# Query and key rows laid out channel by channel, by eight transfers a step, with the maximum rows after them

### Which function is being tuned?

```python
qw = to_win(q) * scale
kw = to_win(k)
attn = jax.nn.softmax(jnp.einsum('whnd,whmd->whnm', qw, kw), axis=-1)
o = jnp.einsum('whnm,whmd->whnd', attn, vw) + lepe      # lepe: a 3x3 convolution of v in the window
```

### Which lines change?

`parts` holds the queries' channels in rows 0 to 63 and the keys' in rows 64 to 127, each as a high and a low half of 512 columns. Before, each transfer took the 16 channels of one head and wrote 32 consecutive rows: sixteen transfers a step, and the two transfers of maximum rows stood behind the first four of them. After, each transfer takes the 32 channels of two heads and writes every second one of the 128 rows: eight transfers a step, and the two transfers of maximum rows stand behind all eight. The order of the 64 rows of a head is another one, the same for queries and keys.

```diff
-CAT_DMAS = 4 * NH // 2
+CAT_DMAS = 4
...
-                    for j in range(NH):
-                        if t.P:
+                        for h in range(2):
                             for side, cat in ((0, qcat), (1, kcat)):
-                                for half in range(2):
-
-                                    s = parts[HB * side + D * j:HB * side + D * j + D, t.P.q % 2, :, :]
-                                    rows = bass.AP(tensor=s.tensor, offset=s.offset + (0 if side else WT * half),
-                                                   ap=[[s.ap[0][0], D], [WT if side else 0, 2], [1, WT]])
-                                    at = HALF * (j % 2) + 2 * D * half
-                                    sp.dma_start(cat[at:at + 2 * D, t.P.q, j // 2, :], rows) \
-                                        .then_inc(s_cat[j // 2][t.P.q], DMA)
-                        if j == 0 and t.R:
-                            if t.R.w == 0 and t.R.branch == 0:
-                                sp.wait_ge(s_kset, 2 * (b + 1))
-                            sp.wait_ge(s_ae, a_emptied(a_no["max_rows", t.nR]))
-                            if t.nR >= 2:
-                                sp.wait_ge(s_af, filled(a_no["scores", t.nR - 2, U - 1]))
-                            settle(sp)
-                            for odd in range(2):
-                                sp.dma_start(qmax[HALF * odd:HALF * odd + 2, t.R.q % 2, :, :],
-                                             mxb[U * odd:U * odd + U, :]).then_inc(s_mrow, DMA)
+                                two = parts[HB * side + 2 * D * h:HB * side + 2 * D * h + 2 * D, t.P.q % 2, :, :]
+                                for low in range(2):
+                                    rows = bass.AP(tensor=two.tensor, offset=two.offset + WT * side * low,
+                                                   ap=[[two.ap[0][0], 2 * D], [0 if side else WT, 2], [1, WT]])
+                                    sp.dma_start(cat[low:P:2, t.P.q, h, :], rows) \
+                                        .then_inc(s_cat[h][t.P.q], DMA)
+                    if t.R:
+                        if t.R.w == 0 and t.R.branch == 0:
+                            sp.wait_ge(s_kset, 2 * (b + 1))
+                        sp.wait_ge(s_ae, a_emptied(a_no["max_rows", t.nR]))
+                        if t.nR >= 2:
+                            sp.wait_ge(s_af, filled(a_no["scores", t.nR - 2, U - 1]))
+                        settle(sp)
+                        for odd in range(2):
+                            sp.dma_start(qmax[HALF * odd:HALF * odd + 2, t.R.q % 2, :, :],
+                                         mxb[U * odd:U * odd + U, :]).then_inc(s_mrow, DMA)
```

### What does the profiler show before the change?

The page is one execution under the profiler, slowest core; times in us unless marked ns, Lnnn a source line. Parts: engine busy times, 40 slices in busy tenths (PEclk is TensorE's granted clock), DMA queues, the critical chain, the costliest instruction groups (busy, mean ns, idle before and its releaser), DMA issues. The chain is left out here.

```text
span 5751.6 us, 112522 instructions
## 1 busy us (share of the span) xinstructions
PE 5366.8 (93%) x31662; PEld 1902.4 (33%) x31662; DVE 4548.6 (79%) x11509; ACT 3734.2 (65%) x8085; POOL 3679.3 (64%) x6550
## 2 busy tenths in 40 slices
PE   5999998987999998978999998969999999979998
PEld 3222222433222223442222223442222224434443
DVE  6999997557999996567999994568999985468888
ACT  5777786326777885346778884356778872356665
POOL 5888885126888883136888882147888861157777
PEclk6999999997999999987999999978999999989999
DMA  3222221122222221121222221122222211121111
GB/s 73 43 42 43 42 42 41 44 52 57 43 42 43 42 42 42 47 68 38 43 42 42 42 42 41 46 65 43 42 42 42 42 34 52 36 54 52 44 52 41
DMA packets 330230, 262.75 MB, mean 46 GB/s; under 512 B 89744, under 2 KB 288208, under 8 KB 329680
## 3 DMA queue, kind: packets, MB, share of 16 engines
q1 hardware_dynamic: 329680, 256.35, 19.4%
HBM read 69.39 MB, written 50.33 MB: 21 GB/s over the span
## 5 line engine op out<-in xcount | busy, mean ns | idle before, releaser
L1105 DVE TENSOR_REDUCE mx<-ps 128x1 f32<-128x512 f32 x4096 | 2601.1, 684 | 257.5 <-PE ps L643 247.6
L910 ACT ACTIVATE work<-ps 128x512 f32<-128x512 f32 x4096 | 2228.6, 599 | 678.1 <-PE ps L635 657.8
L643 PE MATMUL ps<-work 64*128 64x512 f16 x4096 | 1576.7, 389 | 38.4 <-DMA work<-parts 31.0
L629 PE MATMUL ps<-work 64*128 64x512 f16 x4096 | 1234.2, 382 | 5.9 <-issue 4.4
L635 PE MATMUL ps<-work 64*128 64x512 f16 x4096 | 1216.4, 378 | 0.0
L1405 POOL TENSOR_TENSOR cv_acc<-cv_acc,cv_tmp 128x192 f32<-128x192 f32 (+1 forms) x1792 | 1130.3, 631 | 0.0
L1399 POOL TENSOR_SCALAR cv_tmp<-vT,cw 128x192 f32<-128x192 f32 (+1 forms) x2048 | 900.2, 443 | 319.8 <-POOL cv_acc L1405 319.8
L672 PE MATMUL ps<-work,vaug 128*20 128x512 f32 x8192 | 1080.5, 599 | 18.8 <-ACT o_sb L922 10.5
L973 ACT ACTIVATE work<-ps,cols 128x512 f32<-128x512 f32 x512 | 352.0, 688 | 757.2 <-PE ps L762 753.7
L1314 POOL TENSOR_TENSOR lnr<-mv,konst 128x4 f32<-128x4 f32 (+1 forms) x224 | 45.8, 205 | 1047.3 <-DVE mv L1055 1047.3
L629 PEld LDWEIGHTS ps<-work 64*128 64x128 f16 x4096 | 234.4, 94 | 1180.2 <-ACT work L910 867.2
(11 more groups left out here) (131 smaller groups left out, 7065.1 us busy)
## 6 DMA issues: line engine op xcount, KB each, us to landing
work<-parts SPq DMA_DIRECT2D x4096, 32.0 KB, 2.0
work<-in_x SPq DMA_DIRECT2D x128, 128.0 KB, 2.8
xn_scratch<-work SPq DMA_DIRECT2D x128, 128.0 KB, 2.4
imgT<-xn_scratch SPq DMA_DIRECT2D x128, 128.0 KB, 2.7
imgT<-in_x SPq DMA_DIRECT2D x128, 128.0 KB, 2.7
x_scratch<-imgT SPq DMA_DIRECT2D x128, 128.0 KB, 2.3
att<-x_scratch SPq DMA_DIRECT2D x32, 512.0 KB, 4.7
out<-work SPq DMA_DIRECT2D x32, 512.0 KB, 3.5
```

The costliest lines, as they stand in the source:

```text
L629: pe.matmul(a_bank(n), kcat[rows, t.T.q, h, P * i:P * i + P], qcat[rows, t.T.q, h, :], start=True, stop=False, tile_position=(HALF * odd, ...
L643: pe.matmul(v_bank(n), qcat[rows, win.q, mh, P * mi:P * mi + P], kcat[rows, win.q, mh, :], start=True, stop=True, tile_position=(HALF * od ...
L910: act.activation(probs[:, (U * t.nT + u) % PROBS, :], a_bank(n), ACT.Exp).then_inc(s_ae, 1)
L1105: dve.tensor_reduce(mx[:, win.q % 2, odd, 0, unit:unit + 1], v_bank(n), AX.X, ALU.max, negate=True) \
```

### How long did it take before?

| | before |
|---|---|
| median of 3 runs | 5752.89 us |
| profiled execution's own time | 5753.66 us |
| its span | 5751.6 us |
| mean granted TensorE clock | 0.954 |
| TensorE matmul busy | 5366.8 us (93%) |
| VectorE busy | 4548.6 us (79%) |
| ScalarE busy | 3734.2 us (65%) |
| GpSimd busy | 3679.3 us (64%) |
| DMA engines' share of the span | 19.4% |
| TensorE matmul busy, 300 to 500 us (attention of the first image) | 200.00 of 200 us |
| VectorE, ScalarE, GpSimd busy, same stretch | 186.71, 158.43, 166.24 us |

### What happened to the run time?

New time over old: 1.0682, so slower.

| | before | after |
|---|---|---|
| median, four runs each | 5755.44 us | 6145.89 us |
| ratio | | 1.0682 [1.0669, 1.0694] |
| profiled execution's own time | 5753.66 us | 6139.82 us |
| its span | 5751.6 us | 6137.8 us |
| mean granted TensorE clock | 0.954 | 0.954 |

The change makes the kernel slower by 390 us, 6.8%.

A forecast was written before the change was run, and what follows sets the result against it. It took SyncE's serial order, with the maximum rows behind eight transfers, to bound each attention slot: 5753 + 360 for longer slots - 45 for the pipeline's fill, about 6068 us, range 5950 to 6160.

The forecast's parts named there:

- The halved issues: SyncE, attention: half the issues at 0.59 us each save about 5 us a slot, but the end does not wait for it.
- TensorE stands ahead of the first scores of nearly every slot: Attention: maximum rows go out 2.5 us later, past 505.6, so TensorE waits in some 248 slots; slack was about 0.4 us.
- The loop: Attention slot, first scores through copy, split and eight issues to landed maximum rows: 14.5 us instead of 13.02, 360 us in all.
- the 0.44 of one slot of before: SyncE: gap of 0.44 us between the eight issues' end at 11.4 us and the maximum rows' issues.
- every slot was taken to be as short as the loop allows: Attention: some 248 slots each 1.45 us longer, at 14.5 us, 360 us in all.
- the saving while the pipeline fills: Pipeline fill: waits for the halves shrink with half the issues, giving back perhaps 45 us over four images.
- The way to the other side that the prediction held the strongest: Maximum rows land much sooner, slot stays 13.02 us, only the fill's saving shows: 5708 us; chance of faster 0.05.

### Why was the prediction right in its direction and its cause, and short in two sizes?

The main cause of the measured loss is the order: the two transfers of maximum rows left SyncE behind eight transfers instead of four, landed after TensorE wanted them, and so set the length of nearly every slot. It is shown from both sides. With the wide transfers kept and the maximum rows back behind the first four, the kernel took 5744.08 us against 5753.41 before; with the old sixteen transfers kept and the maximum rows behind the first eight, 6126.36 us; the change itself took 6145.89 us.

Point by point:

- **The halved issues buy next to nothing: right.** The prediction held that SyncE's time was not what the end waits for. The wide transfers with the maximum rows at their old place gave 9 us, although SyncE issues eight transfers fewer a slot.
- **TensorE stands ahead of the first scores of nearly every slot: right.** It named some 248 slots; in the trace after TensorE's weight loads wait 244 times for the maximum rows, 409.0 us in all, where the trace before has 11 waits of 2.7 us in all. The idle time of the matmuls ahead of the scores rose from 5.9 to 366.0 us.
- **The loop: right in its make-up, a little long.** Counted from the first scores of a slot, predicted and measured: queries and keys copied 4.45 and 4.44 us, split done 6.3 and 6.48, eight issues done 11.4 and 11.67, second transfer of maximum rows issued 12.5 and about 12.5, next first scores 14.5 and 14.32. The later split and issues were made up for by the gap ahead of the maximum rows, 0.12 us where the prediction kept the 0.44 of one slot of before (the median of before is 0.12 too). From the issue to the first scores it took about 1.8 us, not the 2.0 in which the larger transfers land. A loop of 14.33 us, the commonest distance from split to split, against 13.03 before makes 1.30 x 244 = 317 us over the 244 slots past the fill; the prediction had 360.
- **What failed first: every slot was taken to be as short as the loop allows.** From the starts of all splits past the fill, the mean slot is 14.63 us, not 14.33; the rest is 72 us. Of that, 31 us fall in 43 slots in which one of SyncE's issues took over 0.8 us, often 1.3, instead of 0.6, and 28 us in 12 slots (11 of them with such an issue too) in which the granted clock fell for a few microseconds. The other 13 us are spread over the rest, 5 of them in the first slots past the fill, where the clock is still low in both kernels. The kernel before has 114 slow issues, with 89 us over the usual in all, yet the 110 slots that hold one without a fall of the clock are together only 2 us longer than the usual. They cost next to nothing until the stream that issues became part of the loop. The trace before showed them, in the view of tile `parts` (ns min/median/max):

```profile
L486 SPq DMA_DIRECT2D work<-parts x4096: 567/592/1980, 112.8 to 4711.2; - x196
```

- **What failed second: the saving while the pipeline fills.** The prediction gave 45 us; measured are 10, and about as much with the maximum rows back behind the first four. The matmuls' wait of 31.0 us in 4 gaps became 20.7 in 4, and the long first slot of each image fell from 19.9 to 17.5 us. The row that the step named, 39.1 us in 8 waits, is of TensorE's weight loads, and the matmuls' row of 31.0 us in the same view shows the same gaps from the other queue; 45 us is more than such gaps hold. Nor does half the issues halve a gap, since the landing and the split ahead of the issues stay.

The sum, from the splits' distances: 317 + 72 - 10 = 379 us between the first and the last split of the four images, where the two spans differ by 386; the other 7 us lie outside of those stretches. The prediction's total of 315 us was short by a fifth. That it was not shorter is luck in part: the loop that it made too long, by 43 us in all, stands in for more than half of the 72 us that it left out.

The way to the other side that the prediction held the strongest, that the maximum rows land much sooner than inferred, did not come about: from their issue to the first scores it took only 0.2 us less. In a slot of the trace after, the second issue alone ends at 461.91, and TensorE's matmuls were ready at 461.83. The range, 5950 to 6160 us, held the result near its upper end.

In the same slot the maximum rows were ready in `mxb` 4.3 us before SyncE reached their issue (456.24 to 460.53), and in between SyncE issued the transfers ahead of them. The Trainium skill says, in "DMA: Bandwidth & Descriptors" (Anatomy of one DMA — SWDGE (gpsimd) path; the transfers here are issued by SyncE), that the DMA engines do not wait on semaphores: a wait is held by the sequencer that issues, ahead of the dispatch. The trace fits this: in that slot SyncE issued nothing from 461.91 until 469.64, when the next split was done (469.54).

### What carries over to other kernels?

Where one engine issues all transfers in program order, the question is not how many there are, but how many stand ahead of the one that is wanted first. Put the transfer with the least slack ahead, even if it is the smallest, and count the slack from the timeline: issue of the last one plus landing, against the start of its reader. Before a stream with spare time is taken for harmless, see how unsteady its issues are, since all of that comes into the open once the stream is part of the loop. And a second engine can hold the loop a little longer than one slot of another kernel suggests: with the maximum rows behind six of the eight transfers the kernel took 5835.51 us, where 5760 to 5820 was expected, as in nearly half of the slots the split started about 0.4 us later, behind GpSimd's convolution.

### What did the runs show of the hardware that was not expected?

The width of a transfer did not change what its issue costs SyncE: 0.592 us for 32 rows of 1 KB, 0.599 for 64 rows of 1 KB and 0.592 for 64 rows of 2 KB (the stores to `xn_scratch`). About one in 37 takes over 0.8 us, mostly about 1.3 (114 of 4096 before, 54 of 2048 after; with the eight wide transfers and the maximum rows behind the first four, 16 of 2048). In SyncE's timeline after, one slot with such an issue and the next one without:

```profile
425.94 5.80 SPq L483 DMA_DIRECT2D work<-parts  x8
431.87 1.39 SPq L493 DMA_DIRECT2D work<-mxb  x2
440.98 5.10 SPq L483 DMA_DIRECT2D work<-parts  x8
446.20 1.38 SPq L493 DMA_DIRECT2D work<-mxb  x2
```

From the first of these transfers to the next slot's it is 15.04 us instead of 14.3. The long issue of that slot, 1.31 us from 429.15, falls together with a packet of the queue that the page calls instruction (queue, packets, MB, share, from 425.9 to 431.8 us):

```profile
q8 instruction: 1, 0.02, 1.0%
```

The execution has 231 such packets. One of them is under way in 113 of the 114 long issues before and in 52 of the 54 after, but only in 138 of the 3982 others before and in 66 of the 1994 others after. So the long issues go with these packets; that a packet itself delays the issue is not shown.

The second is TensorE's clock. After a stand of 2.02 us for the maximum rows it fell to the lower level, 1.2 GHz, for part of the next 4 us (timeline after, then busy time in three stretches, with the granted clock as the third number from the end):

```profile
507.28 0.09 PEld L626 LDWEIGHTS ps<-work 64*128 64x128 f16 x1 [2.02 <-DMA work<-mxb]
...
508.03 1.87 PE L669 MATMUL ps<-work,vaug 128*20 128x512 f32 x8
```

```profile
505.00:508.00 3.00, 1.22 (x10) 0.47 (x9) 1.84 (x5) 1.10 (x4) 2.59 (x6) 1.00 0.08 21
508.00:512.00 4.00, 4.00 (x18) 0.86 (x16) 2.36 (x4) 2.16 (x5) 2.23 (x4) 0.57 0.00 0
512.00:516.00 4.00, 4.00 (x31) 1.00 (x31) 2.96 (x7) 3.33 (x7) 1.77 (x2) 1.00 0.00 0
```

The eight matmuls of L669 took 1.87 us there and 1.05 at 2.4 GHz. Past the fill the clock fell in this way in 12 slots, after stands of 2.02 to 2.85 us. The usual stand of 1.5 us left it alone, and so did some 30 others of over 2 us, up to 2.92; what decides between them is open. The Trainium skill's "TensorE: Matmul & The Clock Gate" (What's actually happening) calls the throttled clock the default, which activity releases. The fall after the stand, and the 1.00 once the engine had worked again, agree with it.
